# Weight loads of 49 instead of 64 columns in an attention kernel's probabilities times values

### Which function is being tuned?

```python
h = _ln(t, ln1_s, ln1_b)
q = (h @ wq + bq).reshape(N, S, NHEADS, dh)
k = (h @ wk + bk).reshape(N, S, NHEADS, dh)
v = (h @ wv + bv).reshape(N, S, NHEADS, dh)
scores = jnp.einsum('nqhd,nkhd->nhqk', q, k) / np.sqrt(dh)
attn = jax.nn.softmax(scores, axis=-1)
o = jnp.einsum('nhqk,nkhd->nqhd', attn, v).reshape(N, S, D)
t = t + o @ wo + bo
h = _ln(t, ln2_s, ln2_b)
t = t + jax.nn.gelu(h @ w1 + b1) @ w2 + b2
```

### What does the change do?

The stationary operand of each product is 49 columns of `pt`, not 64, so that each product writes 49 rows of `ps_pv` and not 64. `pt` loses its 15 columns of padding. Rows 49 to 63 and 113 to 127 of `ps_pv`, which VectorE still reads with the others, are set to 1.0 once at the start. The small bias product at the start, which wrote to `ps_pv`, now writes to `ps_xc`.

```diff
-        pt = sb("probs_t", [P, PAIRS, HEADS * TOK + WS - TOK])
+        pt = sb("probs_t", [P, PAIRS, HEADS * TOK])
...
-                act.activation(pt[:, p, 0:HEADS * TOK].rearrange("k (e n) -> k e n", e=2),
+                act.activation(pt[:, p, :].rearrange("k (e n) -> k e n", e=2),
...
+            dve.memset(ps_pv[:, :], 1.0)
...
-            dve.tensor_tensor(cols[0:C, BO:BO + 1], cols[0:C, BO:BO + 1], ps_pv[0:C, 0:1], ALU.add).then_inc(
+            dve.tensor_tensor(cols[0:C, BO:BO + 1], cols[0:C, BO:BO + 1], ps_xc[0:C, 0:1], ALU.add).then_inc(
...
-            pe.matmul(ps_pv[0:C, 0:1], woraw[:, :], cols[0:C, BVT:BVT + 1], start=True, stop=True).then_inc(
+            pe.matmul(ps_xc[0:C, 0:1], woraw[:, :], cols[0:C, BVT:BVT + 1], start=True, stop=True,
+                      skip_group_check=True).then_inc(
...
-                        to = ps_pv[WS * odd:WS * odd + WS, 0:PAIRS * HEADS * VA].rearrange(
+                        to = ps_pv[WS * odd:WS * odd + TOK, 0:PAIRS * HEADS * VA].rearrange(
                             "q (a w h d) -> q a w h d", a=2, w=2, d=VA)[:, half, :, h, :]
-                        ins = pe.matmul(to, pt[:, p, at:at + WS], vd[:, m % VR, p, h, :, :], start=True, stop=True,
+                        ins = pe.matmul(to, pt[:, p, at:at + TOK], vd[:, m % VR, p, h, :, :], start=True, stop=True,
```

### What does the profiler show before the change?

One profiled execution on the slowest core, in us unless ns is written; L12 is line 12 of the kernel. 1 busy time (PEld: TensorE's weight loads), 2 busy tenths in 40 slices (PEclk: granted clock), 3 DMA queues, 4 the chain that ended last, 5 costly groups with the idle time before them and its releaser, 6 DMA issues.

```text
span 5561.1 us, 226903 instructions
## 1 busy us (share of the span) xinstructions
PE 5255.0 (94%) x96016; PEld 4120.8 (74%) x96016; DVE 3480.8 (63%) x5850; ACT 3529.1 (63%) x5398; POOL 3275.6 (59%) x4463
## 2 busy tenths in 40 slices
PE   7999999996899999999999999999999999999998
PEld 7999999996666666666666666666666666666665
DVE  4444444443567776776767676777766767776673
ACT  4444444443577777776777776777776777777674
POOL 1000000002577777777777777777777777777774
PEclk9999999998699999999999999999999999999996
DMA  6455554542666666666666666666666666666662
GB/s 165 122 130 132 125 141 122 137 122 60 132 139 139 140 140 141 139 140 132 140 138 142 140 140 133 138 140 139 142 141 132 142 140 140 139 139 142 133 140 46
DMA packets 1154820, 740.27 MB, mean 133 GB/s; under 512 B 452852, under 2 KB 1141076, under 8 KB 1153716
## 3 DMA queue, kind: packets, MB, share of 16 engines
q1 hardware_dynamic: 1153812, 725.76, 58.6%
HBM read 409.02 MB, written 316.46 MB: 130 GB/s over the span
## 4 chain that ended last, share of the span: by engine, by line
PE 63%; issue 7%; DVE 3%; ACT 3%; POOL 0%; ACTq 0%; DVEq 0%; POOLq 0%
PE ps_pv L1069 14%; PE ps_ring L1136 8%; PE ps_s L1023 5%; PE ps_ring L1006 4%; PE ps_xc L1111 4%; PE ps_ring L997 4%; PE ps_t L1023 4%; PE ps_ring L1128 4%; PE ps_ring L1014 4%; PE ps_ring L1008 3%; PE ps_ring L1007 3%; DVE b_rest L931 2%; ACT b_sq_hi L796 2%; PE ps_ring L1097 2%; PE ps_ring L1015 2%
## 5 line engine op out<-in xcount | busy, mean ns | idle before, releaser
L888 DVE TENSOR_REDUCE b_mx<-ps_s 113x12 f32<-113x588 f32 x1024 | 783.8, 765 | 205.0 <-PE ps_s L1023 204.6
L1069 PEld LDWEIGHTS ps_pv<-b_vd,b_probs_t 128*64 128x64 f32 x24576 | 775.6, 140 | 164.2 <-issue 155.1
L788 ACT ACTIVATE b_probs_t<-ps_t 128x588 f32<-128x588 f32 x1024 | 667.6, 652 | 307.6 <-PE ps_t L1023 307.6
L1069 PE MATMUL ps_pv<-b_vd,b_probs_t 128*64 128x18 f32 x24576 | 826.8, 214 | 0.0
L694 POOL TENSOR_TENSOR b_mid_lo<-b_mid,b_mid_hi 128x392 fp32r<-128x392 f32 x768 | 789.2, 1028 | 43.3
L225 POOL TENSOR_SCALAR xn<-xin,aff 128x2016 f32<-128x2016 f32 x64 | 93.4, 1470 | 1152.4 <-DVE aff L332 1152.4
L749 POOL TENSOR_TENSOR b_outs<-b_y,b_xs 96x392 f32<-96x392 f32 x256 | 316.8, 1237 | 443.5 <-DVE b_y L969 443.5
L803 ACT ACTIVATE b_mid<-ps_ring,b_cols 128x392 f32<-128x392 f32 x768 | 438.5, 587 | 202.0 <-PE ps_ring L1008 186.3
L775 ACT ACTIVATE b_lg<-ps_ring,b_cols 96x392 f32<-96x392 f32 x512 | 298.4, 583 | 325.7 <-PE ps_ring L1015 322.7
L736 POOL TENSOR_SCALAR b_planes<-b_rest 96x784 bf16<-96x784 f32 x256 | 215.5, 842 | 452.2 <-DVE b_rest L935 452.2
L291 DVE TENSOR_TENSOR xt_lo<-xt,xt_hi 128x896 fp32r<-128x896 f32 x96 | 104.8, 1092 | 602.2 <-ACT xt_hi L254 602.2
(11 more groups left out here) (133 smaller groups left out, 12014.8 us busy)
## 6 DMA issues: line engine op xcount, KB each, us to landing
stacked_qk<-b_planes SPq DMA_DIRECT2D x512, 220.5 KB, 2.9
b_q_st<-stacked_qk SPq DMA_DIRECT2D x512, 220.5 KB, 4.3
b_k_st<-stacked_qk SPq DMA_DIRECT2D x512, 220.5 KB, 5.7
toep<-filters_padded SPq DMA_DIRECT2D x96, 936.5 KB, 7.0
stacked_qk<-b_planes SPq DMA_DIRECT2D x512, 147.0 KB, 2.4
stacked_qk<-b_planes SPq DMA_DIRECT2D x512, 73.5 KB, 1.9
b_xs<-x_scratch SPq DMA_DIRECT2D x224, 147.0 KB, 2.8
out<-b_outs SPq DMA_DIRECT2D x224, 147.0 KB, 3.2
```

The source lines that it names most:

```text
L788: act.activation(pt[:, p, 0:HEADS * TOK].rearrange("k (e n) -> k e n", e=2), ps_t[:, :, 0:HPAIR * TOK], ACT.Exp, scale=float(DH) ** -0.5). ...
L888: dve.tensor_reduce(mx[0:rows_q, :].rearrange("q (e m p) -> q e m p", e=2, p=PAIRS)[:, :, :, p], ps_s[0:rows_q, :, 0:HPAIR * TOK].rearrang ...
L1069: ins = pe.matmul(to, pt[:, p, at:at + WS], vd[:, m % VR, p, h, :, :], start=True, stop=True, skip_group_check=True)
```

### How fast was the old version?

| | before |
|---|---|
| median of 3 runs | 5549.4 us (5547.65 to 5557.69) |
| the profiled execution | 5562.92 us, span 5561.1 us |
| TensorE matmul (PE) busy | 5255.0 us, 94% |
| TensorE weight load (PEld) busy | 4120.8 us, 74% |
| VectorE (DVE) busy | 3480.8 us, 63% |
| ScalarE (ACT) busy | 3529.1 us, 63% |
| GpSimd (POOL) busy | 3275.6 us, 59% |
| PE's share of the chain that ended last | 63%, of it L1069 14% |
| granted TensorE clock, 3000 to 3144 us | 1.00 |

### Faster or slower?

The edit hardly moved the run time (-0.44%).

| | before | after |
|---|---|---|
| median of 7 runs on the same chip | 5557.69 us (5547.65 to 5564.38) | 5534.25 us (5517.69 to 5541.92) |
| ratio | | 0.9956, 95% interval 0.9939 to 0.9974 |
| the profiled execution | 5562.92 us, span 5561.1 us | 5534.25 us, span 5532.4 us |
| PE, PEld busy | 5255.0, 4120.8 us | 5091.4, 3962.3 us |
| DVE, ACT, POOL busy | 3480.8, 3529.1, 3275.6 us | 3516.9, 3512.6, 3278.0 us |

The kernel is faster by 0.44%, 23 us; about 67 us were forecast, and 5534 us lies above the range of 5450 to 5525 us. TensorE is busy 164 us less, VectorE 36 us more. Neither is a saving or a loss of the span by itself.

The account below looks back on a forecast made before the run. It took a cycle of about 15.8 us per strip, 256 strips, through TensorE, ScalarE and VectorE as the bound. 0.26 us x 256 = 67 us off 5549 gave 5482; it predicted 5484 us, 8 in 10 between 5450 and 5525.

Parts of the forecast that it names:

- the load sets the pace: Probabilities times values: narrowing loads from 64 to 49 columns saves about 0.3 us per half, 0.6 us per strip.
- 0.26 us of the early half pass on: Half ahead of the MLP matmuls of L1006: about 0.26 us of its 0.3 us gain counts.
- The limit named: Third group of MLP matmuls waits for the first Gelu, which cannot start before the activation table load ends at 3028.05.
- the late half gives nothing: Half beside the normalised input: TensorE already waits for VectorE at L1111, so ending earlier there gains nothing.
- the sum of the forecast: Whole kernel: 0.26 us x 256 = 67 us, so 5549 - 67 = 5482 us.
- half the gain (5515 us): Probabilities times values: the step has a fixed part and gives half as much, about 5515 us.
- none (5549 us): Probabilities times values: the matmul and not the load sets the step, leaving 5549 us.
- the way named to the other side: Longer TensorE waits lower its granted clock for a stretch of about 100 us, ending near 5600 us; slower overall 0.04.

### Why was the prediction wrong?

The change made the kernel 0.44% faster, 5557.7 to 5534.3 us, where 67 us or 1.2% were forecast. The main cause: the 0.30 us per step that TensorE gained were used up by a subtraction of VectorE (`sq_lo`, which makes the low part of the second layer norm's squares; both inputs in SBUF) that does not get on while GpSimd runs a subtraction of its own (`mid_lo`, the low part of the MLP's hidden values). It grew from 0.88 to 1.19 us per step, because it started 0.3 us earlier and still ended 0.42 us after GpSimd's. The ordinary step stayed at 15.8 us (15.81 before, 15.79 after). With a wait that lets VectorE go first in both, the kernel with 64 columns took 5475.4 us and that with 49 took 5386.6 us: 89 us, more than was forecast. Of these some 77 are 0.30 us in each of 256 steps (15.47 to 15.17); the rest goes with stretches of low clock, of which the profiled execution with 64 columns had three amid the steps and that with 49 none.

Point by point. The early half of probabilities times values stands ahead of the first MLP matmuls, the late half between the output projection and the last scores:

- That the load sets the pace, and 49 columns save 0.3 us per half: right. A half of 48 loads went from 1.48 to 1.18 us, and with 32 columns to 0.84 us: with 64, 49 and 32 columns that is 28.5, 22.4 and 15.5 ns from load to load (the length less one load of 140, 127 and 112 ns, over 47), a straight line with 0.4 ns a column.
- That 0.26 us of the early half pass on, since the third group of MLP matmuls cannot start before the first Gelu: right up to that place, where 0.30 us were measured. The forecast's own figures leave 0.29 us and not 0.26, a slip that costs 8 us. The limit named was real: with the wait on GpSimd and 32 columns that group did wait for the Gelu, and the kernel took 5383.0 us, against 5386.6 with 49, a difference within the noise.
- That the late half gives nothing, since VectorE's normalised input comes last there: right. With the wait on GpSimd and the narrow load in the late half only, the step was 15.48 us against 15.47 with it in neither; with it in the early half only, 15.17 us, the same as in both.
- That TensorE waits for VectorE in the stretch to the matmul on the squares, and that the early half's 0.26 us still come through it in full, 256 times (the sum of the forecast): this is the step that failed. It took VectorE's work for a latency of fixed length that moves earlier as a whole when its input does. The runs showed the gain given back in this very stretch: 3.32 us before, 3.63 us after. In fact the subtraction on that path was not running its own time even before: 0.88 us where it takes 0.56 us alone. Its end hung on GpSimd, whose chain of work begins at the output `y` of VectorE and does not contain probabilities times values. The step was a loop through GpSimd: with two more copies on that engine, 0.28 us, the step with 64 columns grew by 0.28 us and the kernel took 5636.9 us, 85 us more. The account named only TensorE, ScalarE and VectorE; no wait in this stretch of the profile names GpSimd. The two smaller outcomes that were named, half the gain (5515 us) and none (5549 us), rested on the pace of the loads, and not on this.
- That longer waits of TensorE lower its granted clock was the way named to the other side, near 5600 us. It did not come, but the clock did change its pattern: amid the steps the trace before has 4 stretches at 1.2 GHz of 13.65 to 20.48 us (68 us in all), that after has 15 of 3.41 us (51 us). The steps with such stretches took 26 us longer than ordinary ones in all before, 23 us after. It cost nothing more.

Where the gain came from, by the two profiled executions, which differ by 28.7 us (the medians by 23). Of these 20.2 lie in the 240 steps from the 11th on, and 8.5 before and after them, where the software pipeline fills and drains. In the steps: every eighth step, in which GpSimd has one copy more, had taken 16.05 us before. Now 11 of these steps took 15.16 us, since the copy made GpSimd late enough to lose the race; 13 others still took about 16.05. Against 31 of 16.05 before that is some 11 us (31 x 0.25 less 13 x 0.25, and 11 x 0.63). The ordinary step gave 0.02 us x 190, 4 us; the steps with a stretch of low clock 3 us, and those behind one, 15.6 us where the others take 15.8, about another 3 us. So even the small gain that was measured came in half from luck in the order of two subtractions, and not by the way that was forecast.

The test that could have told it beforehand was in the profile: the mean of that subtraction, 901 ns, beside 552 ns for another subtraction of VectorE with the same shape and both inputs in SBUF (`h_lo`), and about 550 ns for those with one input in PSUM.

### What carries over to other kernels?

When an operation on the path has the shape of its neighbours and takes longer than they do, ask what it is standing behind before you move its start: here an engine that no wait names. Where, as here, an operation of VectorE with both inputs in SBUF and one of GpSimd want to run at the same time, order them by a wait, the one on the path first, and do not leave it to a race; that wait alone brought 2.5%, 138 us, six times the change. And look whether a saved piece is on the loop that sets the step: with that wait in place the step went from 15.47 to 15.17 us with the narrower load in the early half alone, and stayed at 15.48 with it in the late half alone.

### What did the runs show of the hardware?

- More work on an engine can make the kernel faster. Two copies more per step on GpSimd (0.28 us) took the kernel with 49 columns from 0.9956 to 0.9716 of the time before and that with 64 columns from 1 to 1.0156, because in the one they turned the order of the two subtractions round and in the other not.
- The hold is all or nothing and not a sharing of speed: a VectorE subtraction of 0.56 us that came 0.25 us into a GpSimd subtraction of 1.02 us took 1.19 us, one that came 0.56 us into it took 0.88 us, both ended 0.42 us after it, and GpSimd's kept its 1.02 us. The other way round, GpSimd's 1.02 us became 1.42 to 1.45 us. With one of VectorE's inputs in PSUM there was no hold (0.55 us, begun 0.31 us into GpSimd's).
- A second hold of the same kind may stand on GpSimd's part of the loop, in every step and in every kernel here; no run tried to move it. GpSimd's sum of outputs starts 0.16 us into VectorE's `h_lo` subtraction and takes 1.23 to 1.25 us. In the last step, where no `h_lo` runs beside it, it took 0.97 us in each of the twelve traces. Kernel after, an ordinary step and the last:

```profile
3052.68 0.55 DVE L975 TENSOR_TENSOR b_h_lo<-b_h,b_h_hi 96x392 fp32r<-96x392 f32 x1
3052.84 1.23 POOL L749 TENSOR_TENSOR b_outs<-b_y,b_xs 96x392 f32<-96x392 f32 x1 [1.55 <-DVE b_y L970]
...
5528.51 0.97 POOL L749 TENSOR_TENSOR b_outs<-b_y,b_xs 96x392 f32<-96x392 f32 x1 [2.09 <-DVE b_y L970]
```

- The kernel after, in which TensorE has less work in a step of the same length, had 15 brief stretches of low clock, 3.41 us each, where the kernel before had 4 of 13.65 to 20.48 us. In them the granted clock is 1.2 GHz and the matmuls with 392 columns start 0.33 us apart and not 0.18. It is one profiled execution of each, so that the link with the idle time is seen and not shown. Rows of the kernel after: what TensorE did ahead of one of them (busy 2.29 of 3.50 us, at 2.4 GHz), the stretch itself, and one without (us, busy times of PE, PEld, DVE, ACT and POOL, then PEclk):

```profile
3013.70:3017.20 3.50, 2.29 (x46) 1.66 (x46) 2.52 (x5) 1.59 (x5) 1.89 (x3) 1.00 0.62 147
3017.20:3020.60 3.40, 3.40 (x34) 2.29 (x32) 3.04 (x6) 1.20 (x3) 1.66 (x2) 0.52 0.51 136
3063.90:3067.30 3.40, 3.32 (x51) 2.53 (x51) 2.30 (x6) 1.66 (x3) 2.54 (x2) 1.00 0.81 217
```

A step with such a stretch took 17.2 to 17.6 us and the next one 15.5 to 15.6 us, so that part of it was made up.
